# Dense chain of a graph network: W_up's stage ahead of everything, and x1 turned once for two weights

### What is the reference?

```python
# x: 1250 x 1024 float32; 40,000 edges (src, dst); W_up: 256 x 1024; the other weights: 1024 x 1024
x1 = _layernorm(x + gat_out @ W_up)                   # gat_out: 1250 x 256, from the attention stages

def _sage_layer(h, edge_src, edge_dst, deg_inv, W_self, W_neigh, b):
    msg = h[edge_src]
    agg = jax.ops.segment_sum(msg, edge_dst, num_segments=h.shape[0])
    mean = agg * deg_inv[:, None]
    return h @ W_self + mean @ W_neigh + b

h  = jax.nn.relu(_sage_layer(x1, ..., W_self0, W_neigh0, b0))
x2 = _layernorm(x1 + _sage_layer(h, ..., W_self1, W_neigh1, b1))
# then x3 from a sparse weight made dense (wt_tab), and two graph convolutions with W1 and W2
```

### What was edited?

All ten tiles of `up` come first. Then each tile of x1 is loaded and turned once, in `n1`'s name, and multiplied by W_neigh0 and, in the next job, by W_self0; `e1` no longer has left tiles of its own. The slots in which the right rows of `n1`, `e1` and `a1` are split move with it.

```diff
--- before.py
+++ after.py
@@ -1252,12 +1252,10 @@
 
     FULL = {"up": 2, "n1": KT, "e1": KT, "a1": NT, "n2": KT, "e2": KT, "a2": NT, "x3": KT, "w1": KT, "g1": NT,
             "w2": KT, "g2": NT}
-    order = [("up", 0), ("up", 1), ("up", 2)]
+    order = [("up", i) for i in range(NT)]
     for i in range(NT):
-        order.append(("n1", i))
-        if i + 3 < NT:
-            order.append(("up", i + 3))
-    order += [("e1", i) for i in range(NT)] + [("a1", i) for i in range(NT)]
+        order += [("n1", i), ("e1", i)]
+    order += [("a1", i) for i in range(NT)]
     for i in range(NT):
         order += [("n2", i), ("e2", i)]
     for st in ("a2", "x3", "w1", "g1", "w2", "g2"):
@@ -1297,14 +1295,14 @@
     for k in range(2):
         split("up", k, None, -1)
     for k in range(KT):
-        split("n1", k, None, k // 3)
-        split("e1", k, ("n1", (1, 2, 3, 4, 5, 6, 8, 9)[k]), 0)
+        split("n1", k, None, k)
+        split("e1", k, None, (8, 8, 9, 9, 9, 9, 10, 10)[k])
         split("n2", k, ("a1", min(k + 2, 9) if k >= 6 else k + 2), 0)
         split("e2", k, ("n2", 0), 0)
         split("x3", k, ("a2", min(k + 2, 9) if k >= 6 else k + 2), 0)
         split("w1", k, ("x3", k + 1), 0)
     for k in range(NT):
-        split("a1", k, ("e1", min(k + 1, 9)), 0)
+        split("a1", k, ("e1", 9), 0)
         split("a2", k, ("e2", 9), 0)
         split("g1", k, ("w1", 9), 1 if k >= 8 else (k + 2, 9)[k >= 5] - 9)
         split("g2", k, ("w2", 9), 1 if k >= 8 else (k + 2, 9)[k >= 3] - 9)
@@ -1312,14 +1310,12 @@
         split("w2", k, ("g1", 9), (-6 if k == 0 else 0) if k < 5 else 1)
 
 
-    KINDS = {"n1": "rows", "e1": "rows", "a1": "table", "n2": "rows", "a2": "table", "x3": "rows", "w1": "rows",
+    KINDS = {"n1": "rows", "a1": "table", "n2": "rows", "a2": "table", "x3": "rows", "w1": "rows",
              "g1": "table", "w2": "held", "g2": "table"}
     ready_in = {}
     for st in ("up",) + tuple(KINDS):
         for i in range(NT):
             slot = job[st, i] - 1
-            if st == "n1":
-                slot = job["n1", i - 1] if i else job["up", 2]
             if st == "w2" and i == 0:
                 slot += 1
             ready_in.setdefault(slot, []).append((st, i))
@@ -1336,7 +1332,7 @@
         if KINDS[what[0]] != "held":
             seen[m % 2] += 16
             landings[what] = seen[m % 2]
-    rows_of = {"n1": "x1", "e1": "x1", "n2": "h1", "x3": "x2", "w1": "x3p"}
+    rows_of = {"n1": "x1", "n2": "h1", "x3": "x2", "w1": "x3p"}
     turns = []
     for j in range(-1, J):
         turns += [what for what in ready_in.get(j, ()) if KINDS.get(what[0]) == "rows"]
@@ -1465,7 +1461,7 @@
 
         def last_use(what):
             st, i = what
-            return job["e2" if st == "n2" else st, i]
+            return job[{"n1": "e1", "n2": "e2"}.get(st, st), i]
 
         block = ctx.enter_context(nc.Block())
 
@@ -1667,7 +1663,7 @@
 
             def begin(j):
                 st, i = order[j]
-                left = ("n2", i) if st == "e2" else (st, i)
+                left = ({"e1": "n1", "e2": "n2"}.get(st, st), i)
                 eng.wait_ge(hi_ready, left_no[left] + 1)
                 eng.wait_ge(lo_ready, left_no[left] + 1)
                 if j >= 3:
@@ -1686,7 +1682,7 @@
                     a = up_no["up", i] % 2
                     high, low = up_hi[:, a, k * P:(k + 1) * P], up_lo[:, a, k * P:(k + 1) * P]
                 else:
-                    a = main_no[("n2", i) if st == "e2" else (st, i)] % 2
+                    a = main_no[{"e1": "n1", "e2": "n2"}.get(st, st), i] % 2
                     high, low = left_hi[:, a, k * P:(k + 1) * P], left_lo[:, a, k * P:(k + 1) * P]
                 b = j % 3
                 if kt == NT and k == kt - 1:
```

### Where does the old version spend its time?

The page is one execution under the profiler, slowest core; times in us unless marked ns, Lnnn a source line. Parts: engine busy times, 40 slices in busy tenths (PEclk is TensorE's granted clock), DMA queues, the critical chain, the costliest instruction groups (busy, mean ns, idle before and its releaser), DMA issues.

```text
span 2645.2 us, 35103 instructions
## 1 busy us (share of the span) xinstructions
PE 2179.0 (82%) x11134; PEld 1790.0 (68%) x11139; DVE 1610.7 (61%) x2575; ACT 611.6 (23%) x1238; POOL 789.3 (30%) x761
## 2 busy tenths in 40 slices
PE   5989958888888830067769999999979999996988
PEld 4167747777777730067658888888868878785876
DVE  7699979999999600288655323432247662354257
ACT  0055542222222100133221112210022111224421
POOL 1588824777788667200010000000000000000000
PEclk9999979999999855588879999999989999998999
DMA  1344422222222310544065335632266654431246
GB/s 49 99 131 152 135 92 61 57 60 58 59 55 61 126 60 2 234 167 165 9 227 192 135 138 202 223 138 84 95 218 229 234 206 162 166 124 56 88 179 213
DMA packets 122390, 339.99 MB, mean 129 GB/s; under 512 B 34404, under 2 KB 42303, under 8 KB 120867
## 3 DMA queue, kind: packets, MB, share of 16 engines
q1 hardware_dynamic: 87395, 282.98, 30.8%
q0 software_dynamic: 33440, 52.83, 6.7%
q10 hardware_dynamic: 1440, 2.62, 0.3%
HBM read 231.96 MB, written 106.22 MB: 128 GB/s over the span
## 4 chain that ended last, share of the span: by engine, by line
PE 40%; DMA 3%; DVE 3%; issue 3%; ACT 1%; SPq 0%; POOL 0%; DVEq 0%; POOLq 0%; ACTq 0%
PE ch_acc L1701 15%; PE ch_acc L1704 15%; PE ch_acc L1703 8%; PE ch_turn L1650 2%; DMA ch_right_in<-s 1%; DMA ch_right_in<-in_L_gnn_W_self_dram 0%; DMA ch_left_in<-x 0%; DVE ch_right_lo_a L1751 0%; PE ch_turn L1658 0%; ACT ch_right_hi_a L1571 0%; DMA s<-ch_y 0%; DMA ch_right_in<-in_L_gnn_W_up_dram 0%; DMA ch_right_in<-z 0%; ACT ch_left_hi L1601 0%; DVE ch_right_lo_b L1751 0%
## 5 line engine op out<-in xcount | busy, mean ns | idle before, releaser
L1701 PE MATMUL ch_acc<-ch_right_hi_a,ch_left_hi 128*128 128x512 f32 x1520 | 604.6, 398 | 26.5 <-issue 23.3
L1704 PE MATMUL ch_acc<-ch_right_lo_a,ch_left_hi 128*128 128x512 f32 x1520 | 599.1, 394 | 0.0
L789 POOL DMA_INDIRECT s_tab<-sc_score,sc_pair_i x444 | 501.6, 1130 | 189.8 <-issue 132.8
L1701 PEld LDWEIGHTS ch_acc<-ch_right_hi_a,ch_left_hi 128*128 128x128 f32 x1520 | 289.4, 190 | 89.0 <-issue 29.5
L1704 PEld LDWEIGHTS ch_acc<-ch_right_lo_a,ch_left_hi 128*128 128x128 f32 x1520 | 289.1, 190 | 62.1
L1703 PE MATMUL ch_acc<-ch_right_hi_a,ch_left_lo 128*128 128x512 f32 x820 | 321.0, 392 | 0.0
L861 PE MATMUL sc_msgs<-sc_xlr_hi,sc_hot_t 128*128 x888 | 231.2, 298 | 62.7 <-issue 31.7
L1164 PE MATMUL so_turn<-so_ident,so_prob 128*128 128x128 f32 x400 | 65.4, 336 | 217.0 <-ACT so_prob L1131 162.8
L298 POOL DMA_INDIRECT edge_tab<-pr_record,pr_slot_i x160 | 202.8, 1267 | 126.7 <-issue 126.7
L809 ACT ACTIVATE sc_hot_w<-sc_hot,sc_weight 128x128 f32<-128x128 f32 x444 | 142.1, 390 | 374.0 <-DVE sc_hot L955 374.0
L861 PEld LDWEIGHTS sc_msgs<-sc_xlr_hi,sc_hot_t 128*128 128x128 f32 x888 | 168.9, 190 | 81.3 <-issue 81.3
(11 more groups left out here) (282 smaller groups left out, 3577.9 us busy)
## 6 DMA issues: line engine op xcount, KB each, us to landing
sc_rows<-row_tab SPq DMA_DIRECT2D x111, 256.0 KB, 3.3
s_tab<-pr_empty SPq DMA_DIRECT2D x10, 2560.0 KB
so_scores<-s_tab SPq DMA_DIRECT2D x10, 2560.0 KB, 11.0
ch_left_in<-adj_tab SPq DMA_DIRECT2D x40, 640.0 KB, 5.1
x<-ch_y SPq DMA_DIRECT2D x30, 512.0 KB, 3.0
ch_left_in<-x SPq DMA_DIRECT2D x30, 512.0 KB, 4.3
ch_row_in<-x SPq DMA_DIRECT2D x30, 512.0 KB, 5.6
z<-ch_y SPq DMA_DIRECT2D x20, 512.0 KB, 2.6
```

Of the source, the lines that this page charges most:

```text
L789: eng.indirect_dma_start(s_tab, bass.IndirectOffsetOnAxis(ap=pair_i[:, c:c + 1], axis=0), score[:, c * HEADS:(c + 1) * HEADS], None).then_ ...
L1701: eng.matmul(here, high, right_hi(n)[:, n0:n0 + 512], start=(k == 0), stop=False, skip_group_check=True)
L1704: mm = eng.matmul(here, high, right_lo(n)[:, n0:n0 + 512], start=False, stop=(k == kt - 1), skip_group_check=True)
```

### How fast was the old version?

| | |
|---|---|
| median of 3 runs | 2624.2 us (2622.78 to 2647.72) |
| the profiled execution: its own time | 2646.95 us |
| its span, first to last instruction | 2645.2 us |
| mean granted TensorE clock | 0.925 |

### What was predicted before the run?

The prediction took TensorE to bound the kernel where the change acts, with VectorE setting the pace of the W_up tiles now put first. Its terms, -9 - 19 + 36 + 9 = +17 us, gave 2641 us, range 2628 to 2655.

### Did it help?

New time over old: 1.0076, so slower.

The changed kernel takes 2640.35 us (median of 10 runs, 2634.05 to 2663.17), the kernel before 2623.47 us (10 runs, 2622.4 to 2647.72): ratio 1.0076, 95% interval 1.0041 to 1.0112, so 0.4 to 1.1% slower. On another chip, with 10 and 31 runs, the ratio was 1.0081, interval 1.0044 to 1.0118. The runs of every kernel that ran ten times fall into two groups some 25 us apart, as the start of the chain does in the traces, so a median moves with the share of each group; between the lower groups alone the changed kernel takes 15.1 us more than the kernel before (2638.27 against 2623.14 us), and 17.9 us more on the other chip (2646.92 against 2629.04 us).

A forecast was written before the change was run, and what follows sets the result against it.

The forecast's parts named there:

- Turning x1 once: W_neigh0 and W_self0 products: ten turns of x1 saved on TensorE, 9 us less; x1's loads and splits were not waited for.
- VectorE paces the exposed stage: W_up stage, all ten tiles first: VectorE needs 5.7 us a tile, so W_neigh0's first product comes 36 us later.
- The stretch behind: Behind W_neigh0's first product: shorter by 7 x 2.7 = 19 us of W_up's products, besides the nine of the turns.
- Ten right rows split in one job: Passage from e1 to a1: all ten splits fall into e1's last tile, gap 7 us, plus 1 to 2 for slower clock.
- The way out: W_up stage and a1: early tiles run at 5 us, a1's rows arrive as fast as used; about 2621 us, not slower.

The follow-up runs named there:

- e2: Not a run but a stage of the kernel, h @ W_self1 in the second layer; its first epilogue came at 408.6 us before, 422.8 us changed.

### Why was the prediction right, and which of its terms was too large?

The main cause: putting all ten tiles of the W_up stage first costs 15.9 us by itself. VectorE's work on a tile, 5.64 us with about 3 us of LayerNorm in it, sets the pace of a stage of which seven tiles had been hidden behind TensorE's products. Marks here are us from the chain's first instruction, since the unchanged code ahead of it varies by 25 us from trace to trace; the main one is the first epilogue of e2 (h @ W_self1 in the second layer), behind everything that the change touches. With the new order alone, x1 still turned twice, that epilogue came at 424.5 us, where the kernel before reached it at 408.6. Turning x1 once brings 7.9 us back (416.6 us), and a gap in TensorE's work at the first aggregation, the a1 stage, costs 6.9 us (423.5 us): +15.9 - 7.9 + 6.9 = +14.9 us (four kernels on a line, one trace each, so the terms add up by construction; each may be off by about 1 us, and with the change's other trace, 422.8 us, the gap is 6.2 and the sum 14.2). The prediction said 2641 us, +17; measured were 2640.35 us, +16.9, and 0.4 to 1.1% more than before. That the two medians meet the forecast within 1 us is luck in part: the marks say 14 to 15 us, and the medians also hold the wandering start of the chain.

That the exposed stage costs the time is shown by the kernel with the new order alone. That VectorE sets its pace is read from the trace, in which it works without a gap but for 4.4 us of waits, and borne out only so far as the next limit allows: without the LayerNorm, which takes 3 us a tile off VectorE, W_neigh0's first product came 7 to 8 us earlier and not 30.

Step by step:

- *Turning x1 once saves 9 us on TensorE; its loads and splits were never waited for.* Right: 7.9 us at the first epilogue of e2, and 9.0 us counted from W_neigh0's first product, between two kernels that both have all W_up tiles first and no gap at a1, one with two passes over x1 and one with a single one. The turns stand 22.8 us apart over two weights, as two turns did in the second layer before the change.
- *VectorE paces the exposed stage at 5.7 us a tile, so W_neigh0's first product comes 36 us later.* Measured: 5.64 us a tile and 36 to 37 us later. The sum ran on VectorE alone, yet some 4 us of waits for transfers lie in the measured 37: in one trace rows of x came late twice (3.7 us), in the other once (3.1 us), and in each a small tile of the W_up stage's left side and the right row behind it once (0.7 us). This wait was left out of the sum; that the sum still hit is in part luck: the first add came 15.0 us into the chain where 15.9 were forecast, and the last epilogue was counted with a right row of 1.2 us that isn't in it.
- *The stretch behind is shorter by 19 us of W_up's products.* Right: with the W_up tiles first and nothing else changed, a start 35.6 us later became a loss of 15.9 us at the first epilogue of e2, so 19.7 us were gained between.
- *Ten right rows split in one job leave a gap at a1, 7 us and 1 to 2 more for the clock.* The mechanism was right and the term too large: splitting five of the ten rows one job earlier closed the gap and gained 6.9 us (6.2 against the other trace), and in the trace of the change TensorE is busy for 10.7 of the 15.3 us from the end of e1 to a1's second tile. The model was the passage into the second aggregation, a2, in the kernel before (25.6 us), where the second tile is interleaved with the first and stops it; a1's first tile uses rows as they come, so the engine is not idle all through, and the clock fell late: 1.00 to 1611 us, 0.82 from there to 1617.3.
- *The way out: W_up tiles at 5 us and rows that come as fast as they are used, about 2621 us.* Neither happened, and 2621 does not follow from the prediction's own terms: nine tiles at 5 in place of 5.7 us are 6.3 us less and the gap 9 us less, which from +17 leaves about +2 us, near 2626. Even without the LayerNorm, which frees VectorE by 3 us a tile, the first product of W_neigh0 came only 7 to 8 us earlier. The next limit is close behind VectorE: loads that the issuing queue sends only behind the store of an earlier epilogue, and that take about 5 us to land; there the adds of the W_up stage stand 5.3 us apart on average. So the way out would not have been open to a faster LayerNorm alone.

Whether bandwidth rather than VectorE held the stage was tested too: with 1.2 in place of 1.6 MB a tile the first product of W_neigh0 came at 71.3 us, against 71.8 and 70.7. It did not. TensorE did not either: in the stage it is busy for 35.8 of 55 us at a mean granted clock of 0.81.

The Trainium skill's page "TensorE: Matmul & The Clock Gate" (section "Wait — 56ns, not 53.3ns?") puts back-to-back products of 512 columns at 426.7 ns at 1.2 GHz and at about 215.7 ns at 2.4 GHz. The traces here agree with the first (0.43 us between products at the lower level). At the higher level 96 products filled 21.9 us between two turns, 228 ns each; where the two differ the measured figure decides, and it is the one that the sum used.

By a count of places, which no run here tests, the saving of the change can't be had without its order in this layout: W_up, W_neigh0 and W_self0 need 2 + 8 + 8 = 18 places for right rows if all three are in use at once, and there are 16. A form with the W_up tiles interleaved and x1 turned once was not tried.

### What carries over to other kernels?

Before a stage that is cheap on the bound engine is moved to the front, add up what the other engines do for it: here TensorE has 2.7 us of products for each tile that costs VectorE 5.64 us, the difference came into the open for the seven tiles that had been hidden, and ten saved turns of x1 could not pay for it. When a pairing takes the slots in which the next stage's operands were prepared, look for places that come free one job earlier; that alone returned 6.9 us.

Compare two traces from the first instruction of the part that changed: here the spans said 10 us faster, and the changed part was 14 us slower.

### What did the runs show of the hardware?

- The part ahead of the chain, unchanged code, ended between 1301.2 and 1326.4 us in the traces of this study: 1325.1 in that of the kernel before, 1301.2, 1302.9 and 1303.2 in three others, 1308.7 in one, 1325.9 to 1326.4 in three. The 25 us between them are more than the whole effect of the change. They arise in one place, the 444 indirect stores of attention scores that GpSimd issues one after another (`s_tab`), each behind a wait for the one three before it: the first starts 398 to 400 us into every trace, the last at 1049.2 to 1051.6 us in three, at 1056.6 in one and at 1073.0 to 1074.5 in four, and the chain starts 251 to 252 us after it in all eight. Why they take longer in some executions is open.
- A load of 128 KB can take as long as one of 512 KB: 5.25 and 5.02 us for W_up's left tile in the chain of waits of the kernel with neither LayerNorm nor full rows of x, beside 5.08 us for x1's tile in the kernel with less of x alone. A row of x cut to 64 KB took 5.74 us in the latter, and its issue held the queue for 3.05 of them. The median of the 128 KB tile, by the DMA view of the W_up stage, was 3.6 us in the change and 5.6 us without the LayerNorm. On top comes its place in the program: it is issued behind a wait for an epilogue; in the change SyncE's queue stood for 47.1 us, in eight waits, ahead of the stores of x1, for the operation of VectorE that ends the LayerNorm (1301 to 1373 us). The Trainium skill's page "DMA: Bandwidth & Descriptors" (section "Anatomy of one DMA — SWDGE (gpsimd) path") says that DMA engines don't wait on semaphores and that a wait happens on the issuing sequencer, before dispatch. The trace agrees: W_up's tile is issued 0.37 us after the store's issue begins at 1357.53 us, right behind the epilogue's add.
